# An expert layer's tail: every fourth tile summed on VectorE in place, and 79 expert blocks for 80

## The edit

The number of blocks is no longer rounded up to an even one: 79. Tiles 3, 7, ..., 31 are left out of TensorE's sums; VectorE adds each of their two answers, times the token's weight, to x1 in place (two instructions, put behind the statistics of the first two tiles of the group), and statistics and normalisation read x1 there. The statistics of another tile wait for the last tile of its pair that TensorE sums.

```diff
--- before.py
+++ after.py
@@ -24,7 +24,6 @@
 EPS = 1e-5
 SCALE = float(DH) ** -0.5
 NBLK = (TOK * TOPK + E * (P - 1)) // P
-NBLK += NBLK % 2
 
 
 CAP = TOK + P
@@ -72,6 +71,9 @@
           + [(TILES - GT, TILES - GT // 2), (TILES - GT // 2, TILES)])
 CHUNK_OF = [n for n, (a, b) in enumerate(CHUNKS) for _ in range(a, b)]
 SUMS = 16
+
+BY_VECTOR = range(GT - 1, TILES, GT)
+BY_TENSOR = [t for t in range(TILES) if t not in BY_VECTOR]
 
 
 def runs(i, lag):
@@ -196,6 +198,8 @@
         banks = ([ps_score[:, a, n:n + 2, :].rearrange("p t d -> p (t d)") for a in range(2) for n in (0, 2)]
                  + [ps_max[:, a].rearrange("p t d -> p (t d)") for a in range(2)] + [ps_unit[:, a] for a in range(2)])
         sums = [banks[n // 2][:, n % 2 * D:(n % 2 + 1) * D] for n in range(SUMS)]
+        def summed(t):
+            return x1[:, t, 0:D] if t in BY_VECTOR else sums[t % SUMS]
 
 
         s_const, s_wqk, s_w, s_experts = (sem("const_loaded"), sem("qk_weights_loaded"), sem("weights_loaded"),
@@ -237,7 +241,7 @@
         s_ys = [sem(f"block_y_written{u}") for u in range(4)]
         s_yt = [sem(f"answers_loaded{n}") for n in range(len(CHUNKS))]
         s_warm = sem("silu_table_loaded")
-        s_diag, s_sum = sem("weight_diagonals"), sem("answers_summed")
+        s_diag, s_sum, s_z = sem("weight_diagonals"), sem("answers_summed"), sem("answer_added_to_x1")
         s_zs, s_zm, s_zv, s_zr, s_zf, s_o = (sem("z_stats"), sem("z_moments"), sem("z_var_eps"), sem("z_rstd"),
                                              sem("z_shift"), sem("out_done"))
         s_out = sem("out_written")
@@ -359,7 +363,7 @@
 
             sp.wait_ge(s_y, NBLK)
             for u in range(4):
-                sp.wait_ge(s_ys[u], 16 * NBLK // 4)
+                sp.wait_ge(s_ys[u], 16 * len(range(u, NBLK, 4)))
             for n, (a, b) in enumerate(CHUNKS):
                 g = a // GT
                 sp.dma_start(answers[g % 2][:, g // 2, a - GT * g:b - GT * g], ys_t[:, a:b, :]).then_inc(s_yt[n], 16)
@@ -641,7 +645,7 @@
 
             for t in range(TILES):
                 act.wait_ge(s_zf, CHUNK_OF[t] + 1)
-                nc.scalar.activation(x1[:, t, 0:D], sums[t % SUMS], ACT.Identity, scale=z_rs[:, t:t + 1],
+                nc.scalar.activation(x1[:, t, 0:D], summed(t), ACT.Identity, scale=z_rs[:, t:t + 1],
                                      bias=z_shift[:, t:t + 1]).then_inc(s_o, 1)
 
         @block.vector
@@ -867,13 +871,36 @@
                     answer_rows(k - 3)
                     y_out(k - 3)
 
+            def add_answer(t, k):
+                g, m = t // GT, t % GT
+                if k == 0:
+                    dve.wait_ge(s_yt[CHUNK_OF[t]], 16)
+                else:
+                    dve.wait_ge(s_z, TOPK * BY_VECTOR.index(t) + k)
+                V_.scalar_tensor_tensor(out=x1[:, t, 0:D], in0=answers[g % 2][:, g // 2, m, (1 - k) * D:(2 - k) * D],
+                                        scalar=w_top[:, k, t:t + 1], in1=x1[:, t, 0:D], op0=ALU.mult,
+                                        op1=ALU.add).then_inc(s_z, 1)
+
+            def z_statistics(t):
+                if t in BY_VECTOR:
+                    dve.wait_ge(s_z, TOPK * BY_VECTOR.index(t) + TOPK)
+                else:
+
+                    last = [n for n in (t // 2 * 2, t // 2 * 2 + 1) if n in BY_TENSOR][-1]
+                    dve.wait_ge(s_sum, BY_TENSOR.index(last) + 1)
+                V_.bn_stats(z_stats[:, t, :], summed(t)).then_inc(s_zs, 1)
+
+            def z_mean_and_variance(t):
+                dve.wait_ge(s_zs, t + 1)
+                V_.bn_aggr(z_moments[:, t, :], z_stats[:, t, :]).then_inc(s_zm, 1)
+
             for t in range(TILES + 1):
                 if t < TILES:
-                    dve.wait_ge(s_sum, t // 2 * 2 + 2)
-                    V_.bn_stats(z_stats[:, t, :], sums[t % SUMS]).then_inc(s_zs, 1)
+                    z_statistics(t)
                 if t >= 1:
-                    dve.wait_ge(s_zs, t)
-                    V_.bn_aggr(z_moments[:, t - 1, :], z_stats[:, t - 1, :]).then_inc(s_zm, 1)
+                    z_mean_and_variance(t - 1)
+                if t < TILES and t % GT < TOPK:
+                    add_answer(t // GT * GT + GT - 1, t % GT)
 
         @block.tensor
         def _(pe):
@@ -1054,20 +1081,18 @@
 
             def answers_into_sum(t):
                 g, m = t // GT, t % GT
-                if t in first_of_chunk:
-                    pe.wait_ge(s_yt[CHUNK_OF[t]], 16)
+                pe.wait_ge(s_yt[CHUNK_OF[t]], 16)
                 for k in range(TOPK):
                     mm = T.matmul(sums[t % SUMS], diags[TOPK * t + k], answers[g % 2][:, g // 2, m, (1 - k) * D:(2 - k) * D],
                                   start=False, stop=(k == TOPK - 1))
                 mm.then_inc(s_sum, 1)
 
-            first_of_chunk = [a for a, b in CHUNKS]
             pe.wait_ge(s_ye, NBLK)
             early = range(0, SUMS, 2)
             for t in early:
                 x1_into_sum(t)
             pe.wait_ge(s_diag, TOPK * TILES)
-            for t in range(TILES):
+            for t in BY_TENSOR:
                 if t not in early:
                     x1_into_sum(t)
                 answers_into_sum(t)
```

## The program it belongs to

```python
x1 = layernorm(x + attention(x))              # 4096 x 256
p = sigmoid(x1 @ gate_w.T); p = p / sum(p)
w, idx = top_k(p, 2); w = w / sum(w)          # 2 of 16 experts per token
gate, up = split(x1 @ gate_up_proj[e])        # for each expert e
y[e] = (silu(gate) * up) @ down_proj[e]
out = layernorm(x1 + sum over e of w[e] * y[e])
```

## Where the time went without the edit

| | |
|---|---|
| median of 3 runs | 646.96 us (646.81 to 647.31) |
| profiled execution, span | 644.86 us, 643.0 us |
| busy share of the span | PE 87%, DVE 59%, ACT 53%, POOL 59% |
| chain that ended last | PE 64%, ACT 9%, DVE 9%, issue 6% |

### Its profile

How to read it: one execution, slowest core, us unless ns; L and a number is a source line. 1 busy time by engine, 2 the same in 40 slices (tenths; PEclk the granted TensorE clock), 3 DMA queues, 4 the chain that set the end, 5 groups by cost and what they waited for, 6 DMA issues and landing times.

```text
span 643.0 us, 13627 instructions
## 1 busy us (share of the span) xinstructions
PE 557.5 (87%) x3976; PEld 424.0 (66%) x3976; DVE 381.2 (59%) x1082; ACT 339.2 (53%) x723; POOL 379.5 (59%) x465
## 2 busy tenths in 40 slices
PE   5377899999999999999999999723999999996993
PEld 3245676777677667677767666412888888885882
DVE  4155576877778787787777765332455555552331
ACT  1204657766765776676677557420455555530233
POOL 3845556778777877877877533541255555553232
PEclk8667899999999999999999989957899999999998
DMA  9374555355344435434533450116455555554952
GB/s 295 112 236 125 161 135 176 96 143 143 102 130 140 130 114 143 137 101 141 140 100 109 134 182 26 50 42 181 126 165 162 163 163 158 165 149 160 382 204 98
DMA packets 101463, 93.55 MB, mean 145 GB/s; under 512 B 8672, under 2 KB 92000, under 8 KB 101088
## 3 DMA queue, kind: packets, MB, share of 16 engines
q1 hardware_dynamic: 93648, 72.41, 38.0%
q0 software_dynamic: 6912, 18.95, 9.5%
q10 hardware_dynamic: 832, 1.32, 0.7%
HBM read 44.08 MB, written 27.36 MB: 111 GB/s over the span
## 4 chain that ended last, share of the span: by engine, by line
PE 64%; ACT 9%; DVE 9%; issue 6%; SPq 5%; DMA 3%; POOL 3%; ACTq 0%; POOLq 0%; DVEq 0%
PE ps_score L1032 11%; PE ps_unit L918 8%; PE ps_score L892 7%; PE ps_max L904 6%; PE ps_unit L939 5%; PE ps_unit L1046 5%; PE ps_unit L961 5%; PE ps_unit L924 4%; DVE negmax L665 3%; PE ps_score L1024 3%; SPq L302 3%; ACT x L539 2%; PE ps_score L1060 2%; DVE attn L692 2%; ACT probs L491 2%
## 5 line engine op out<-in xcount | busy, mean ns | idle before, releaser
L665 DVE TENSOR_REDUCE negmax<-ps_max 128x2 f32<-128x512 f32 x256 | 170.0, 685 | 60.1 <-PE ps_max L904 59.8
L491 ACT ACTIVATE probs<-ps_score 128x1024 f32<-128x1024 f32 x128 | 130.5, 1023 | 57.1 <-PE ps_score L892 51.5
L465 POOL DMA_INDIRECT ys_dram<-planes,answer_i x80 | 77.0, 962 | 72.5 <-issue 44.8
L904 PE MATMUL ps_max<-stacks 96*128 96x256 bf16 x512 | 101.5, 283 | 14.2 <-DMA stacks<-planes 11.4
L395 POOL DMA_INDIRECT xs_dram<-x,slot_i x64 | 63.5, 992 | 39.0 <-DVE slot_i L716 22.4
L1032 PE MATMUL ps_score<-wgu,V 128*128 x320 | 84.3, 387 | 0.0
L403 POOL TENSOR_TENSOR rope_b<-rope_b,cst 128x512 f32<-128x512 f32 x32 | 40.7, 1272 | 66.8 <-ACT rope_b L500 66.8
L892 PE MATMUL ps_score<-stacks 98*128 98x256 bf16 x512 | 78.3, 276 | 0.7 <-ACT probs L491 0.7
L918 PE MATMUL ps_unit<-xT_qk,wqk 128*128 128x256 f32 x256 | 67.4, 410 | 12.8 <-ACT rope_b L500 7.5
L904 PEld LDWEIGHTS ps_max<-stacks 96*128 96x128 bf16 x512 | 47.6, 100 | 43.9 <-DVE negmax L665 15.2
L939 PE MATMUL ps_unit<-probs,V 128*32 128x256 f32 x1024 | 69.7, 390 | 2.0 <-ACT rope_b L500 1.7
(11 more groups left out here) (143 smaller groups left out, 966.1 us busy)
## 6 DMA issues: line engine op xcount, KB each, us to landing
stacks<-planes SPq DMA_DIRECT2D x384, 64.0 KB
probs<-xs_dram SPq DMA_DIRECT2D x80, 129.0 KB, 2.2
xT_qk<-in_xT SPq DMA_DIRECT2D x16, 256.0 KB, 2.8
wgu<-in_gup SPq DMA_DIRECT2D x4, 1024.0 KB
xT_v<-in_xT SPq DMA_DIRECT2D x16, 256.0 KB, 2.8
xn<-in_x SPq DMA_DIRECT2D x16, 256.0 KB
stacks<-ys_dram SPq DMA_DIRECT2D x3, 1024.0 KB, 11.7
wgu<-ys_dram SPq DMA_DIRECT2D x3, 1024.0 KB, 13.8
```

The source lines that it names most:

```text
L465: pool.indirect_dma_start(out=ys_dram, out_offset=bass.IndirectOffsetOnAxis(ap=answer_i[:, u4:u4 + 1], axis=0), in_=yb[:, u4, :], in_offse ...
L491: nc.scalar.activation(probs[:, slot], ps_score[:, pair % 2], ACT.Exp, scale=SCALE).then_inc(s_exp, 1)
L665: V_.tensor_reduce(negmax[:, :, h // 8, h % 8], ps_max[:, h % 2], X, ALU.max, negate=True).then_inc(s_red, 1)
L904: mm = T.matmul(ps_max[:, head % 2, qt, :], stacks[0:QROWS, b % 3, 0, head, qt * P:(qt + 1) * P], stacks[0:QROWS, b % 3, 1, head, :], star ...
```

## Measured

New time over old: 0.983, so faster.

The changed kernel takes 635.88 us (634.56 to 637.88, 4 runs) against 646.88 us before in the same measurement: ratio 0.983, 95% interval 0.980 to 0.986. The profiled executions differ by a little less, 633.2 against 643.0 us of span; the profiled execution of the kernel before took 644.86 us, 2 us less than its median.

The account below looks back on a forecast made before the run. The prediction took TensorE to be on the path that sets the end: 646.96 - 1.63 (block) - 10.3 (tail sums) + 0.8 (later end) + 0.4 (load waits) = 636.2 us, range 634.3 to 638.6.

Parts of the forecast that it names:

- TensorE's tail work, 10.3 us less: Tail: TensorE loses eight tiles of 0.43 + 0.86 us, 10.3 us, all of it on the path.
- VectorE has room for the adds: Tail: a group of four costs VectorE 3.3 us against TensorE's 3.0 to 3.9; it falls a little behind, then catches up.
- One block of experts less, 1.63 us: Expert blocks: one block less removes 1.63 us from TensorE's path.
- 0.4 us for TensorE's waits on the loads between groups: Early tail groups: loads take 2.7 us per group, just under TensorE's 3.0; 0.4 us added for waits.
- 0.8 us at the end, from VectorE's statistics, aggregations and adds standing ahead of tile 30, TensorE's last: End of tail: 2.1 us of VectorE work stands ahead of tile 30's, so the tail starts about 0.8 us later.
- The strongest way to the other side: Tail: TensorE, waiting for loads, keeps the 0.63 clock; 27.5 us take 43.7, ending about 652 us; chance of slower 0.03.

## Afterwards

### Why the prediction was right

It said 636.2 us, and 635.88 was measured. The main cause is the one that it named: TensorE set the end of the tail, and eight tiles of 0.43 + 0.86 us were taken off it, which made its stretch of the tail 10.34 us shorter.

- **TensorE's tail work, 10.3 us less.** Right in mechanism and size. From the first answers matmul to the last sum TensorE took 39.60 us before and 29.26 us after, both without what the low clock of the first matmuls added by its varying length: 10.34 us. With matmuls of the same size put back on TensorE it was 39.61 us again, and the kernel took 0.998 (0.995 to 1.000) of the time before, although VectorE still did its adds. With the new tail alone, and 80 blocks as before, it took 0.987 (0.983 to 0.991) of the time before.
- **VectorE has room for the adds.** Right. An add took 454 ns, where 479 was assumed. With the adds left out TensorE's stretch was 29.25 us, the same to 0.01 us. VectorE has even more room than the sum of durations said: its statistics are listed at 0.43 us, but the next instruction starts 0.34 to 0.35 us later, so that a group of four tiles needs some 2.4 us and not 3.3 (four times 0.34 + 0.08, and two adds 0.37 us apart). So it didn't fall behind in the early groups, for each of which TensorE takes 3.02 us at full clock (not up to 3.5): it waited 0.5 to 1.4 us for TensorE ahead of every group but the first.
- **One block of experts less, 1.63 us.** Right, within what the runs can tell. The traces with 79 blocks need 1.3 us less for that stage on average than those with 80, with up to 0.8 us between traces of as many blocks; 79 blocks alone gave a ratio of 0.9985 (0.9957 to 1.0012).
- **0.4 us for TensorE's waits on the loads between groups.** There were none: after its one wait of 4.6 us for the first answers, TensorE waited for no other load; they came at 387 GB/s between 600 and 610 us. In the two profiled executions a similar sum was lost to something else, by luck. TensorE's first matmuls behind that wait run at the 0.50 clock; beyond the first six, which cost the same in both, that took 0.92 us more after and 0.23 us before. The change doesn't explain the difference: in the seven traces this loss lies between 0.23 and 1.52 us, 1.52 where the matmuls were put back and 0.84 with the old tail.
- **0.8 us at the end, from VectorE's statistics, aggregations and adds standing ahead of tile 30, TensorE's last.** Right in size by luck, through a wrong step. From TensorE's last sum to the end of the span it took 11.47 us after and 10.57 before, 0.9 us more. But VectorE began tile 30's statistics at 622.04, only 0.3 us after its sum was done at 621.73; its work was sized by durations, and it overlaps. What held the end was GpSimd, which turns the statistics to scale and shift in a chain of four small instructions per group (the last group in halves). The aggregation of tile 27 stands behind the statistics of tile 28, which wait for tile 29's sum (at 620.43), so GpSimd's chain for tiles 24 to 27 begins 0.6 us after that sum, before as after. Before, TensorE needed 2.6 us more for tiles 30 and 31, and GpSimd was through and waiting. After, only tile 30 is left, 1.3 us, and the chains for tiles 28 and 29 and for 30 and 31 queue behind that for 24 to 27. With the aggregation of tiles 3, 7, ..., 31 placed directly behind their statistics, and nothing else moved, it took 10.73 us, which gives back 0.74 of the 0.9 us. With VectorE's adds left out it took 11.17: 0.6 of the 0.9 us is there without any add, and the other 0.3 goes with the adds, beside which GpSimd's instructions take longer.

VectorE at tile 30's statistics in the changed kernel, and GpSimd's chain for tiles 24 to 27 and the start of the next in the kernel before, which GpSimd reaches after waiting 0.75 us:

```profile
622.04 0.42 DVE L891 BATCH_NORM_STATS2 y<-ps_unit 128x6 f32<-128x256 f32 x1
```

```profile
630.47 0.19 POOL L471 TENSOR_SCALAR y<-y 128x4 f32<-128x4 f32 x1 [3.34 <-DVE y L876]
...
632.11 0.20 POOL L476 TENSOR_TENSOR y<-y 128x4 f32<-128x4 f32 x1
633.06 0.19 POOL L471 TENSOR_SCALAR y<-y 128x2 f32<-128x2 f32 x1 [0.75 <-DVE y L876]
```

The strongest way to the other side, that TensorE would keep a low clock over the tail because it has to wait between groups, didn't come about: it waited for nothing after the first load, and the clock was full again 3 to 6 us after its first answers matmul in every trace.

In sum, for the two profiled executions: 1.05 us from the earlier start of the tail (the block, less what came late in code that is the same), 9.65 us on TensorE (10.34 less 0.69 for the clock), and 0.9 us given back at the end make the 9.8 us between the spans of 643.0 and 633.2. The medians differ by 11.0 us; the four runs of the changed kernel spread over 3.3 us, so that the time came within 0.3 us of 636.2 is luck too. What the runs bear out is the 10.3 us on TensorE.

### What to carry to other kernels

When one engine bounds a stage and another waits for it, the gain of moving work is the bounding engine's own time per piece; it can be read from the chain, and the receiving engine's room from the distance between the starts of its instructions and not from their durations. Then look at the last pieces once more: a shorter spacing at the bounding engine can make a small chain on a third engine queue where it used to have time. What a stage has ready (here an aggregation) shouldn't stand in order behind something that waits for the next stage's input.

### What the runs showed of the hardware

GpSimd's instructions on tiny tiles of 128x4 grew where VectorE ran its adds beside them: the power (the -1/2 of the variance) from 1.01 to 1.25 us and the first of the chain (variance plus epsilon) from 0.19 to 0.33 us, and with the adds left out they were back at 1.01 and 0.19 us. With the aggregation placed directly behind the last tile's statistics, the adds fell beside another of the instructions: the power took 1.01 and the first instruction 0.19 us again, and the last of the chain for tiles 24 to 27, at 618.18 beside an add that began at 618.14, took 0.48 us in place of 0.20. Both of an add's tensors, the answers and x1, lie in SBUF. The Trainium skill says in "SBUF — State Buffer", section "Who interferes with whom", that a VectorE instruction with two SBUF inputs contends with a GpSimd instruction that reads SBUF; the traces agree, at 0.14 to 0.28 us an instruction.

TensorE's clock was at 0.50 for the first answers matmuls, behind a wait of 4.3 to 4.9 us for the loads, in all seven traces. The first six matmuls then took 2.9 us in each, against 1.29 us at full clock; what the low clock cost beyond these, 0.23 to 1.52 us, differed from trace to trace more than any side effect of the change.
